# Two more pairs of row blocks by Strassen's scheme, with part of the first sums on GpSimd

### What is the reference?

```python
# first layer: 4-bit activations, 3-bit weights, then a product with adj
x = _layernorm(x + _L0_gnn_ref(x, adj, ...), axis=-1)

# second layer, called with Coefficient2 = A = adj
def adjacent_mat(adj):
    adj = adj + jnp.eye(adj.shape[0], dtype=adj.dtype)
    deg = jnp.sum(adj, axis=1)
    dinv = jnp.where(deg > 0, deg ** (-0.5), 0.0).astype(adj.dtype)
    return dinv[:, None] * adj * dinv[None, :]

def _L1_gnn_ref(x, Coefficient2, A):
    adj = adjacent_mat((A + A.T) * 0.5)
    y = Coefficient2 @ adj
    y = y @ x
    return y
x = _layernorm(x + _L1_gnn_ref(x, adj, adj), axis=-1)
```

### What does the change do?

- Six pairs go through the scheme instead of four, and three row blocks ahead of them go directly instead of seven; the last one stays. So there are eight units of sums instead of six, and other cells of the transposed adjacency take the results (`FORMS`).
- Of a unit's four first sums GpSimd makes the last two (`mix_rest`), and VectorE the first two. GpSimd does them after `rstd` of the row blocks that were finished before.
- The products of a pair wait for one result of the unit each, in the order in which these come, instead of for all four; the merge of a pair takes its products in the new order.
- The sums of the half of `u` that was in `bb` and parts of `nat` go to columns of `at_hi` and `at_lo` that the first row blocks no longer need. Both `u` units use the same scratch.
- On ScalarE, `relu(0)` and `relu(1)` come ahead of `x_hi(3)` and `x_hi(4)`, and `at_high(2, 0, 1, 2)` ahead of `sum_rows(2, 3, 1)`.

```diff
@@ -38,11 +38,11 @@
     WN = F * F
     EARLY = 2
     FH = F // 2
-    ROWS = (0, 1, 2, 3, 4, 5, 14, 6, 7, 8, 9, 10, 11, 12, 13, 15)
-    PLAIN = 7
-    PAIRS = 4
-    FORMS = (((2, 0), (2, 1), (3, 0), (7, 0)), ((4, 0), (4, 1), (5, 0), (5, 1)),
-             ((14, 0), (14, 1), (9, 0), (11, 0)), ((6, 0), (6, 1), (7, 1), (13, 0)))
+    ROWS = (0, 1, 14, 2, 3, 4, 5, 6, 7, 8, 9, 10, 11, 12, 13, 15)
+    PLAIN = 3
+    PAIRS = 6
+    FORMS = (((14, 0), (3, 0), (14, 1), (2, 0)),) + (((3, 1), (14, 0), (5, 0), (14, 1)), ((2, 0), (3, 0), (7, 0), (4, 0))) * 2
+    FORMS = FORMS + FORMS[1:2]
     LAST = (slice(0, 3 * F // 4), slice(3 * F // 4, F))
 
     x_blk = x.rearrange("(b p) f -> b p f", p=P)
@@ -119,14 +119,11 @@
 
         at_hk = at_hi[:, :, :].rearrange("p (k t) c -> p k t c", t=2)
         at_lk = at_lo[:, :, :].rearrange("p (k t) c -> p k t c", t=2)
-        mix_s = [t[:, h * H:h * H + H, 0:2 * P].bitcast(F32) for t in (at_hi, at_lo) for h in range(2)]
         bb_f = bb[:, :, :, :, :].rearrange("p n a k f -> p (n a k f)")
-        mix_t = [t.rearrange("p (k b c) -> p k b c", b=2, c=P) for t in (
-            bb_f.bitcast(F32)[:, 0:2 * F], bb_f.bitcast(F32)[:, 2 * F:4 * F], nat[:, 1, 0:2 * F], nat[:, 1, 2 * F:4 * F])]
-        t_outer = [sa[:, :, :, :].rearrange("p n k f -> p (n k f)").bitcast(F16).rearrange(
-            "p (k t f) -> p k t f", k=J, t=2), bb_f.rearrange("p (k t f) -> p k t f", k=J, t=2)]
-        pool3 = [t[:, h * J:h * J + J, 1, 3 * P:4 * P].bitcast(F32) for t, h in ((at_hk, 0), (at_hk, 1), (at_lk, 0))]
-        part1, part2, part3 = pool3
+        mix_f = [bb_f.bitcast(F32)[:, 0:2 * F], bb_f.bitcast(F32)[:, 2 * F:4 * F], nat[:, 1, 0:2 * F], nat[:, 1, 2 * F:4 * F]]
+        t_outer = sa[:, :, :, :].rearrange("p n k f -> p (n k f)").bitcast(F16).rearrange("p (k t f) -> p k t f", k=J, t=2)
+        parts = [t[:, h * J:h * J + J, 1, 2 * P:3 * P].bitcast(F32) for t, h in ((at_hk, 0), (at_hk, 1), (at_lk, 0))]
+        part1, part2, part3 = parts
 
         xr = at_hi[:, :, N // 2:N].bitcast(F32)
         t1 = at_lo[:, 2:4, N // 2:N].bitcast(F32)
...
@@ -263,24 +261,34 @@
             return ROWS[PLAIN + 2 * r], ROWS[PLAIN + 2 * r + 1]
 
         def pair_bank(r):
-            return TB if r % 2 == 0 else 0
+            return 0 if r % 2 == 0 else TB
 
         def u_cell(h, q, t, n):
             u = q_u[:, :, t, n * FH:(n + 1) * FH] if h == 0 else z[:, H:NB, t, n * FH:(n + 1) * FH]
             return u.rearrange("p (k q) (b c) -> p k q b c", q=2, c=P)[:, :, q, :, :]
 
         def t_cell(h, f, t):
-            v = z[:, J * h:J * h + J, t, :] if f < 2 else t_outer[h][:, :, t, :]
-            return v[:, :, f % 2 * FH:(f % 2 + 1) * FH].rearrange("p k (b c) -> p k b c", c=P)
+            if h == 1:
+                v = (at_hi, at_lo)[t][:, J * f:J * f + J, 0:FH]
+            else:
+                v = (z[:, 0:J, t, :] if f < 2 else t_outer[:, :, t, :])[:, :, f % 2 * FH:(f % 2 + 1) * FH]
+            return v.rearrange("p k (b c) -> p k b c", c=P)
 
         def a_cell(t, m, q):
             return t[:, :, q, m * P:(m + 1) * P]
 
         def mixed(w):
             if w < 2:
-                v = mix_t if w == 0 else [t.rearrange("p (k b) c -> p k b c", b=2) for t in mix_s]
-                return v
-            return mix_s
+                return [t.rearrange("p (k b c) -> p k b c", b=2, c=P) for t in mix_f]
+            return [t.rearrange("p (k c) -> p k c", c=P) for t in mix_f]
+
+        def mix_parts(w, n):
+            if w < 2:
+                q, c = ((0, 1), (0, 0), (1, 1), (1, 0))[n]
+                return u_cell(w, q, 0, c), u_cell(w, q, 1, c)
+            m0, m1 = pair_rows(w - 2)
+            m, q = ((m1, 0), (m1, 1), (m0, 0), (m0, 1))[n]
+            return a_cell(at_hk, m, q), a_cell(at_lk, m, q)
 
         def mixed_out(w, f, t):
             if w < 2:
@@ -498,8 +506,29 @@
                 if m == NZD - 1:
                     pool.wait_ge(dg_step, 12)
                     nc.gpsimd.tensor_tensor(dpow[:, :], degm[:, :], nhalf[:, :], ALU.pow).then_inc(dg_pow, 1)
-            for m in range(NB, 2 * NB - 1):
-                rstd(m, True)
+
+            def mix_rest(w):
+
+                v = mixed(w)
+                if w == 0:
+                    pool.wait_ge(u_free, NB)
+                if w == 1:
+                    pool.wait_ge(ld_ust, 16)
+                for n in range(2, 4):
+                    if w > 0:
+                        pool.wait_ge(mix_lo, 4 * w - 3 + n)
+                    hi, lo = mix_parts(w, n)
+                    nc.gpsimd.tensor_tensor(v[n], hi, lo, ALU.add).then_inc(mix_pool, 1)
+
+            for m in range(PLAIN):
+                mix_rest(m)
+                rstd(NB + m, True)
+            mix_rest(PLAIN)
+            for r in range(PAIRS):
+                rstd(NB + PLAIN + 2 * r, True)
+                rstd(NB + PLAIN + 2 * r + 1, True)
+                if r < PAIRS - 2:
+                    mix_rest(4 + r)
             pool.wait_ge(mv_done, 2 * NB)
             nc.gpsimd.tensor_tensor(rv[:, 1, 0:1], mv[:, 1, 1:2], cst[:, 0:1], ALU.add).then_inc(ve_done, 1)
             pool.wait_ge(ve_done, 2 * NB)
@@ -614,21 +643,22 @@
                 order = (0, 2, 1, 3)
                 for s in range(4):
                     act.wait_ge(mix_sum, 4 * w + s + 1)
+                    if w == 1:
+                        act.wait_ge(x5_ready, 2)
                     if w == 2:
-                        act.wait_ge(x5_ready, J)
+                        act.wait_ge(x5_ready, PLAIN)
+                        if s == 3:
+                            act.wait_ge(prod, 1)
                     if w == 3:
-                        act.wait_ge(x5_ready, J + 2)
-                    if w == 4:
-                        act.wait_ge(x5_ready, PLAIN)
-                    if w == 5:
-                        act.wait_ge(prod, 7)
+                        act.wait_ge(prod, (3, 3, 4, 5)[s])
+                    if w > 3:
+                        act.wait_ge(prod, 7 * (w - 3) + (1 if w == 4 else 0))
                     nc.scalar.activation(mixed_out(w, order[s], 0), mixed(w)[(1, 0, 2, 3)[s]], ACT.Copy,
                                          scale=0.25).then_inc(mix_hi, 1)
 
             def p1_copy(r):
 
                 act.wait_ge(prod, 7 * r + 2)
-                act.wait_ge(x5_ready, J)
                 act.wait_ge(c4_more, 2)
                 if r > 0:
                     act.wait_ge(x5_free, PLAIN + 2 * r)
@@ -649,9 +679,13 @@
             for c in range(FC):
                 weight_int(c)
             x_hi(2)
+            relu(0)
+            x_hi(3)
+            relu(1)
+            x_hi(4)
             sums = [3, 4, 6, 7, 9, 10, 11, 12]
-            for b in range(NB):
-                if b >= 1:
+            for b in range(2, NB):
+                if b >= 3:
                     relu(b - 1)
                 if b + 3 < NB:
                     x_hi(b + 3)
@@ -679,8 +713,9 @@
             sum_rows(2, 1, 1)
             x1_out(2)
             sum_rows(2, 2, 1)
+            at_high(2, 0, 1, 2)
             sum_rows(2, 3, 1)
-            at_high(2, 0, 1, 2, 3, 4, 5, 6)
+            at_high(2, 3, 4, 5, 6)
             x1_out(3)
             at_high(2, 7, 8, 9, 10, 11)
             x1_out(4)
@@ -716,22 +751,17 @@
                 u_high(i)
             mix_high(0)
             normalise(NB)
+            mix_high(1)
             normalise(NB + 1)
-            mix_high(1)
+            mix_high(2)
             normalise(NB + 2)
-            mix_high(2)
-            normalise(NB + 3)
-            normalise(NB + 4)
             mix_high(3)
-            normalise(NB + 5)
-            normalise(NB + 6)
-            mix_high(4)
             for r in range(PAIRS):
                 p1_copy(r)
                 normalise(NB + PLAIN + 2 * r)
                 normalise(NB + PLAIN + 2 * r + 1)
-                if r == 0:
-                    mix_high(5)
+                if r < PAIRS - 2:
+                    mix_high(4 + r)
             act.wait_ge(last_out, 2)
             act.dma_start(out_blk[NB - 1, :, F // 2:F], x1t[:, 1, F // 2:F]).then_inc(st_end, 16)
 
@@ -940,13 +970,7 @@
                 v = mixed(w)
 
                 def part(n):
-                    if w < 2:
-                        q, c = ((0, 1), (0, 0), (1, 1), (1, 0))[n]
-                        hi, lo = u_cell(w, q, 0, c), u_cell(w, q, 1, c)
-                    else:
-                        m0, m1 = pair_rows(w - 2)
-                        m, q = ((m1, 0), (m1, 1), (m0, 0), (m0, 1))[n]
-                        hi, lo = a_cell(at_hk, m, q), a_cell(at_lk, m, q)
+                    hi, lo = mix_parts(w, n)
                     nc.vector.tensor_tensor(v[n], hi, lo, ALU.add).then_inc(mix_part, 1)
 
                 def low(s):
@@ -959,14 +983,11 @@
                     dve.wait_ge(u_free, NB)
                 if w == 1:
                     dve.wait_ge(ld_ust, 16)
-                    dve.wait_ge(x5_ready, 2)
                 part(0)
```

(71 more changed lines are left out.)

### Where does the old version spend its time?

How to read it: one execution, slowest core, us unless ns; L and a number is a source line. 1 busy time by engine, 2 the same in 40 slices (tenths; PEclk the granted TensorE clock), 3 DMA queues, 4 the chain that set the end, 5 groups by cost and what they waited for, 6 DMA issues and landing times.

```text
span 513.4 us, 7447 instructions
## 1 busy us (share of the span) xinstructions
PE 503.8 (98%) x2859; PEld 295.0 (57%) x2859; DVE 410.6 (80%) x590; ACT 215.4 (42%) x373; POOL 121.4 (24%) x187
## 2 busy tenths in 40 slices
PE   7899999999999999999999999999999999999996
PEld 6688656466554444444444444444444448888884
DVE  5898788977797879879978888866799988985242
ACT  4689767887483135332323323322332233141101
POOL 2654000535335715400000000000033303231101
PEclk9999999999999999999999999999999999999999
DMA  8910543928679953333232323213021112022202
GB/s 284 401 53 1 185 184 103 359 97 303 228 140 266 353 164 124 129 117 108 98 123 83 122 82 124 82 43 122 2 82 41 42 42 82 2 83 83 72 12 82
DMA packets 36219, 65.49 MB, mean 128 GB/s; under 512 B 11096, under 2 KB 11864, under 8 KB 36056
## 3 DMA queue, kind: packets, MB, share of 16 engines
q1 hardware_dynamic: 33792, 57.55, 34.2%
q0 software_dynamic: 2240, 7.34, 3.7%
q10 hardware_dynamic: 152, 0.13, 0.1%
HBM read 50.33 MB, written 11.53 MB: 120 GB/s over the span
## 4 chain that ended last, share of the span: by engine, by line
PE 92%; ACT 2%; DVE 1%; POOL 1%; DMA 1%; issue 1%; SPq 0%; POOLq 0%; DVEq 0%; ACTq 0%
PE ps L1376 32%; PE ps L1305 18%; PE ps L1399 16%; PE ps L1435 14%; PE ps L1251 5%; PE ps L1272 4%; PE ps L1236 1%; DMA at_hi<-in_x_dram 1%; ACT dump L539 1%; ACT at_hi L547 1%; ACT bb L582 0%; DVE xit L798 0%; SPq L299 0%; DVE at_hi L763 0%; POOL bb L485 0%
## 5 line engine op out<-in xcount | busy, mean ns | idle before, releaser
L1376 PE MATMUL ps<-nat,bb 128*128 128x512 f16 x768 | 165.9, 379 | 0.0
L1376 PEld LDWEIGHTS ps<-nat,bb 128*128 128x128 f16 x768 | 75.1, 98 | 90.6
L1305 PE MATMUL ps<-q_u,at_hi 128*128 128x512 f16 x256 | 97.0, 379 | 0.0
L1305 PE MATMUL ps<-q_u,at_lo 128*128 128x512 f16 x256 | 97.0, 379 | 0.0
L603 ACT ACTIVATE bb<-sa,dk 128x512 f16<-128x512 f32 x64 | 44.0, 717 | 113.4 <-DVE sa L905 68.9
L570 ACT ACTIVATE x1t<-lnb,rv 128x512 f32<-128x512 f32 x31 | 25.2, 812 | 113.4 <-POOL rv L477 113.4
L470 POOL TENSOR_TENSOR rv<-mv,cst 128x1 f32<-128x1 f32 x15 | 8.4, 559 | 251.9 <-DVE mv L894 195.7
L921 DVE SCALAR_TENSOR_TENSOR bb<-sa,dk,bb 128x512 f16<-128x512 f32 x64 | 46.2, 749 | 20.4 <-ACT bb L603 20.3
L849 DVE SCALAR_TENSOR_TENSOR at_lo<-ps,s_a,at_hi 128x512 f16<-128x512 f32 x56 | 39.3, 745 | 10.4 <-ACT at_hi L547 10.4
L547 ACT ACTIVATE at_hi<-ps,s_a 128x512 f16<-128x512 f32 x56 | 37.9, 684 | 18.7 <-PE ps L1272 10.5
L905 DVE SCALAR_TENSOR_TENSOR sa<-at_lo,inv_a,sa 128x1024 f32<-128x1024 f16 x32 | 44.2, 1382 | 1.1
(11 more groups left out here) (180 smaller groups left out, 753.3 us busy)
## 6 DMA issues: line engine op xcount, KB each, us to landing
sa<-in_adj_dram SPq DMA_DIRECT2D x32, 512.0 KB, 3.6
nat<-in_adj_dram SPq DMA_DIRECT2D x29, 512.0 KB, 8.0
lnb<-in_x_dram SPq DMA_DIRECT2D x16, 256.0 KB, 3.9
x_scratch<-x1t POOLq DMA_DIRECT2D x16, 256.0 KB, 4.1
lnb<-x_scratch SPq DMA_DIRECT2D x16, 256.0 KB, 2.7
out_dram<-x1t SPq DMA_DIRECT2D x15, 256.0 KB, 2.1
at_hi<-in_x_dram SPq DMA_DIRECT2D x3, 1024.0 KB, 12.8
z_scratch<-bb POOLq DMA_DIRECT2D x12, 256.0 KB, 5.4
```

The costliest lines, as they stand in the source:

```text
L1305: mm = nc.tensor.matmul(ps[:, m % J, :], a[:, k, m * P:(m + 1) * P], q_sb[:, k, :], start=(k == 0 and a is at_hi), stop=(k == NB - 1 and a ...
L1376: mm = nc.tensor.matmul(ps[:, u_bank(i), :], bb[:, n % 2, a, kk, j * P:(j + 1) * P], z[:, k, t, :], start=(k == 0 and a + t == 0), stop=(k ...
```

### How long did it take before?

| what | value |
|---|---|
| device time, median of 3 runs | 515.37 us (515.16 to 515.67) |
| profiled execution, its own time | 515.23 us |
| its span in the trace | 513.4 us |
| TensorE matmuls (PE) | 503.8 us, 98% of the span |
| VectorE (DVE) | 410.6 us, 80% |
| ScalarE (ACT) | 215.4 us, 42% |
| GpSimd (POOL) | 121.4 us, 24% |
| granted TensorE clock | 1.0 (2.4 GHz) over the whole span |

### What was predicted before the run?

TensorE bounded the last stage before; with six pairs it was to fall to VectorE's pace. 515.4 - 5.2 + 12.4 = 522.6 us, lowered to 520.0 for possible early slack, range 509.8 to 526.5.

### Did it help?

The kernel now needs 5.1% more time.

| | before | after |
|---|---|---|
| device time, median of 5 runs | 515.16 us (515.15 to 515.67) | 541.62 us (540.56 to 542.77) |
| ratio, 95% interval | | 1.0506 (1.0494 to 1.0517) |
| span of the profiled execution | 513.4 us | 539.7 us |
| mean granted TensorE clock | 1.0 | 0.974 |

The change makes the kernel 5.1% slower.

A forecast was written before the change was run, and what follows sets the result against it.

The forecast's parts named there:

- The side: Whole kernel against before: slower given chance 0.67, faster 0.27, within 0.2% 0.06.
- Two more pairs save 5.2 us of TensorE, and the ScalarE orders some tenths: TensorE, last stage: each added pair saves 2.59 us, 510.2 us if no product waits; ScalarE orders at the start may add tenths.
- VectorE waits in each unit until GpSimd's small instructions and its first sum are through, 3.8 us: VectorE's units: small instructions end at about 4.9 us, GpSimd's first sum at 7.2, so VectorE stands still 3.8 us.
- Nothing else makes a unit longer; 21 us per pair: VectorE per pair: 17.2 us of operations and merge plus the 3.8 us wait, 21 us against TensorE's 18.1.
- The delay costs only TensorE's waits, 4 us at the first pair and some 12 us in all: TensorE, last stage: waits about 4 us at first pair, 2.6 to 3 us per pair from the third, some 12 us.
- The two together: Whole kernel: saving of 5.2 us and waits of 12.4 us give 522.6 us; 520 put likeliest for uncounted early slack.
- 17.2 us of counted work: VectorE per pair: ten operations, 11.6 us, and a merge, 5.55 us; fits under TensorE's 18.1 only if nothing waits.

### Why was the prediction wrong?

The forecast was slower, 520 us in a range of 509.8 to 526.5; measured were 541.62 against 515.16. The side was right, the size was not: +26.5 us instead of +5.

**The main cause.** With six pairs VectorE sets the time, no longer TensorE. It must make one unit of sums and one merge for each pair, in 18.1 us, the time of seven half-width products on TensorE. It needed 22.69 us. With the six pair units of sums left out altogether the kernel took 509.09 us, so TensorE's side gained what it should. All the rest, 32.5 us, is the sums arriving late. The kernels between split it:

| kernel | VectorE per pair | time |
|---|---|---|
| six pairs, pair units left out (one run) | - | 509.09 us |
| all sums on VectorE, two high parts ahead of ScalarE's normalisations | 19.47 us | 521.34 us |
| all sums on VectorE, ScalarE's order as in the change | 21.53 us | 529.22 us |
| the change | 22.69 us | 541.62 us |

So 12.4 us are GpSimd's sums, and 7.9 us are VectorE's wait for ScalarE behind GpSimd's small instructions. The other 12.3 us are lost even when VectorE does not wait inside a unit: its bare 19.47 us per pair are more than 18.1. Of these, TensorE's waits are only 3.7 us; its last matmul ended 4.4 us later than with the pair units left out, and from there to the end of the kernel it took 12.2 us instead of 5.0. Of the 12.4 us of GpSimd's sums, the four turns behind a merge explain 4 x (22.69 - 21.53) = 4.6 us; each of the three units ahead of them took 15.7 us instead of 13.6, another 6.3; the very first unit gave about 1.2 more.

**Step by step.**

- *Two more pairs save 5.2 us of TensorE, and the ScalarE orders some tenths.* Right: 509.09 us against 515.25 without the pair sums, 5.2 from the pairs and the 1.1 us by which the last stage began earlier.
- *VectorE waits in each unit until GpSimd's small instructions and its first sum are through, 3.8 us.* Right in kind, and a little less in size: 3.38 us in each of the four units behind a merge, 2.25 in the three others. GpSimd's sum took 2.1 us, where 2.35 were counted.
- *Nothing else makes a unit longer; 21 us per pair.* Here the sum fails first. While GpSimd made its second sum, VectorE's subtraction took 3.12 us instead of 1.21: 1.9 us in each of seven units, 13.4 us in all, and a turn of 22.69 us instead of 21. That the two engines get in each other's way stood in the rows of before, where GpSimd's small instructions took 1.21 and 1.42 us beside a busy VectorE and 0.19 and 0.55 alone. I had counted that in one direction only. With a single sum left to GpSimd, the subtraction was back at 1.23 us and the kernel at 535.52.
- *The delay costs only TensorE's waits, 4 us at the first pair and some 12 us in all.* This fails too, in three ways. The waits were 8.1 us at the first pair, none at the second, then 0.8, 4.2, 2.5 and 4.2: 19.7 us. The forecast's own sum was also low: 4 us, and 2.6 to 3 us for each pair from the third to the sixth, give 14.4 to 16, not 12.4. And the end of the kernel did not stay as it was. With VectorE behind, the sixth merge could not start beside the products: the fifth merge ended at 516.5 us, and normalising its rows and then reloading the residual, which its queue holds behind their store, took until 521.9, and the merge itself until 527.9. In all five kernels with six pairs and their sums, 22.9 to 23.2 us passed from the end of the fifth merge to the end of the kernel, so each microsecond by which VectorE reached this point late was one at the end.
- *The two together.* The sum gave 522.6 us, and 541.6 were measured, 19 us more. Told along TensorE and to within half a microsecond, these are 7.3 us of waits more than counted, 7.8 us more for the same matmuls, which behind three of the waits ran at a lower granted clock, and 4.6 us more behind its last matmul (9.5 us to the end, 4.9 before), less the 1.1 us of the ScalarE orders. With faster matmuls TensorE would only have waited longer or been done sooner, since VectorE and the reloads set the end.
- *Why not slower before with four pairs.* GpSimd's sums by themselves cost nothing where VectorE has slack: in the kernel before, with these sums moved to GpSimd and nothing else changed, the wait (2.25 us) and the long subtraction (3.13 us) were there, and the time was 515.35 against 515.03 us (ratio 0.9996 to 1.0015). Seven direct row blocks, 72.5 us, cover the first units there; the three of the change cover 31.

**What locks VectorE.** The operations that grew were those with both operands in SBUF; four with one operand in PSUM took their 0.47 us beside a running GpSimd sum, and one with a single input its 0.69 us. The Trainium skill has this rule, in "SBUF — State Buffer", section "Who interferes with whom": VectorE and GpSimd share a port pair as an exclusive lock, and a VectorE instruction with two SBUF inputs contends with a GpSimd instruction that reads SBUF. The traces agree, with 3.12 us instead of 1.21 for the one and 0.47 unchanged for the other. By that rule, work moved to GpSimd beside such operations does not run beside them, it takes its turn: 2.1 us on GpSimd for 1.14 on VectorE.

**What it was not.** It was not GpSimd's place in its queue alone. With GpSimd's sums ahead of the small instructions, the wait for them was gone, and the kernel still took 540.84 us: three operations of the merge took 3.45 us instead of 1.16, and VectorE waited 2.86 us in each unit for ScalarE, which then stood behind the later small instructions. Nor was it TensorE's clock. The granted clock was 0.50 (1.2 GHz) from 393 to 403 us, where TensorE stood still until 398.1 after a stop at 390.0, and 0.66 on average from 503 to 513, around a wait of 4.2 us; but from 369 us on the chain that ended last ran over VectorE, GpSimd, ScalarE and the reloads, and there VectorE never waited for a product.

Left open: whether the slowness of GpSimd's small instructions beside a busy VectorE (8.1 us for six, against 2.3) is the same lock. No run changed VectorE's operands beside them.

### What carries over to other kernels?

When work on a second engine grows to just fit behind the first, add up its turn from start-to-start times in the trace and include every engine that it waits for in order; here 17.2 us of counted work became 22.7 us. By these traces, moving an elementwise operation to GpSimd relieves VectorE only while VectorE reads one operand from PSUM, has a single input or idles; beside operations with two SBUF inputs it can cost VectorE nearly GpSimd's own duration (1.9 us for a sum of 2.1). And before putting the old ending behind a later start, look at what was hidden under the old bottleneck: normalising, store and reload came into the open here, 5.4 us ahead of the last merge and 5.8 us behind it.

### What did the runs show of the hardware that was not expected?

- GpSimd's small instructions on 128 x 1 values grew most beside a busy VectorE: two row blocks' six instructions took 8.1 us beside back-to-back two-input operations (439.69 to 447.79, with all sums on VectorE) and 2.3 us (516.44 to 518.76 in the change) with VectorE idle.
- The lock-out works both ways when both engines have work queued. At the start of the last stage of the change VectorE's first two sums took 4.29 us instead of 2.33, its next 3.03 instead of 1.22, and GpSimd's two sums beside them 6.23 instead of 4.20; the five together filled 352.64 to 360.0 us, 7.4 us, which is about the sum of their durations alone (3 x 1.14 + 4.2 = 7.6 us).
- GpSimd's add of two 128 x 1024 float16 operands took 2.1 us, 1.8 times VectorE's 1.14 from start to start.
